# Loading the output projection's first operands inside the attention stage, and normalizing its last block later

### What is the reference?

```python
xn = _layernorm(x, axis=-1)
scores = jnp.einsum('bqkgd,bskd->bkgqs', q, k) * scale
scores = jnp.where(causal, jnp.finfo(scores.dtype).min, scores)
attn = jax.nn.softmax(scores, axis=-1)
out = jnp.einsum('bkgqs,bskd->bqkgd', attn, v)
out = out.reshape(B, S, N_EMBD)
return out @ Wo
...
x = x + attention(xn) + experts(xn)
```

### What does the change do?

The output weights `wo` and the first block of `att` are loaded by the sync engine during the last two groups, into buffers that are free by then (`w_hi` and `x_hi`, which the last group doesn't use). Their high and low parts are formed in the last group's steps 16 to 23, on ScalarE and VectorE, in pieces of 128 x 512. The last block of the last group is no longer inverted, multiplied and stored in the attention stage: VectorE inverts it after the output stage's fourth block, GpSimd multiplies it, and it is stored before the load of the last block, which contains it. The buffers and semaphores for this are kept over both stages.

```diff
             "w_in": [sem(f"wgu_in{q}") for q in range(NQ)], "x_in": [sem(f"xb_in{q}") for q in range(NQ)],
+            "wo_hi": w_hi[:, 0:KC * D].rearrange("p (k d) -> p k d", k=KC),
+            "wo_lo": w_hi[:, KC * D:2 * KC * D].rearrange("p (k d) -> p k d", k=KC),
+            "a_hi0": w_hi[:, 2 * KC * D:3 * KC * D].rearrange("p (k d) -> p k d", k=KC),
+            "a_lo0": w_hi[:, 3 * KC * D:4 * KC * D].rearrange("p (k d) -> p k d", k=KC), "a_in0": x_hi[:],
+            "wo_in": sem("wo_in"), "a_ld0": sem("a_ld0"), "w_hi_c": sem("w_hi_c"), "w_lo_c": sem("w_lo_c"),
+            "hi_first": sem("hi_first"), "lo_first": sem("lo_first"),
+            "att_out": sem("att_out"), "att_done": sem("att_done"), "rden_done": sem("rden_done"),
+            "den_done": sem("den_done"),
             "tok_in": sem("tok_in"), "base_out": sem("base_out"), "y_out": sem("yadd_out")}
...
         ones = sb("ones_b", [P, HD])
+        wo = sb("wo", [P, KC, D])
+        C0 = 16
         sps = ps("sps", [P, R, CH])
...
             att[n] for n in ("qk_in", "v_in", "c_in", "c_done", "m_done", "mred_done"))
...
+        att_out, att_done, rden_done, den_done = (car[n] for n in ("att_out", "att_done", "rden_done", "den_done"))
         s_done = sem("s_done")
...
         num_done = sem("num_done")
...
                     store(i, p, JC - 1)
-            for p in range(2):
-                for j in range(JC):
-                    store(BG // 2 - 1, p, j)
+            sp.dma_start(wo[:], t["w_o"].rearrange("(k p) n -> p k n", p=P)).then_inc(car["wo_in"], 16)
+            for j in range(JC):
+                store(BG // 2 - 1, 0, j)
+            sp.wait_ge(s_done, (BG - 1) * NU)
+            sp.dma_start(car["a_in0"].bitcast(F32), t["att"][0, :, :, 0:CH].rearrange("g p s -> p g s")
+                         ).then_inc(car["a_ld0"], 16)
+            for j in range(JC - 1):
+                store(BG // 2 - 1, 1, j)
...
                 group(bg, True)
-            normalize(BG - 1, JC - 1)
             pool.wait_ge(car["y_out"], 16 * E)
...
+                    if not nxt and C0 <= k < C0 + 2 * KC:
+                        n = (k - C0) % KC
+                        if k < C0 + KC:
+                            act.wait_ge(car["wo_in"], 16)
+                            act.wait_ge(s_done, (BG - 1) * NU)
+                            nc.scalar.activation(car["wo_hi"][:, n, :], wo[:, n, :], ACT.Copy).then_inc(car["w_hi_c"], 1)
+                        else:
+                            act.wait_ge(car["a_ld0"], 16)
+                            nc.scalar.activation(car["a_hi0"][:, n, :], car["a_in0"][:, n, :].bitcast(F32),
+                                                 ACT.Copy).then_inc(car["hi_first"], 1)
                     act.wait_ge(pv_done, bg * NK + k + 1)
...
                 for k in range(NK):
+                    if not nxt and C0 <= k < C0 + 2 * KC:
+                        n = (k - C0) % KC
+                        if k < C0 + KC:
+                            dve.wait_ge(car["w_hi_c"], n + 1)
+                            V.tensor_tensor(car["wo_lo"][:, n, :], wo[:, n, :], car["wo_hi"][:, n, :].bitcast(F32),
+                                            ALU.subtract).then_inc(car["w_lo_c"], 1)
+                        else:
+                            dve.wait_ge(car["hi_first"], n + 1)
+                            V.tensor_tensor(car["a_lo0"][:, n, :], car["a_in0"][:, n, :].bitcast(F32),
+                                            car["a_hi0"][:, n, :].bitcast(F32), ALU.subtract).then_inc(car["lo_first"], 1)
                     if nxt:
...
                             invert(bg - 1, JC - 1, part)
-                if not nxt:
-                    for part in range(NT):
-                        invert(bg, JC - 1, part)
...
-def stage_c(nc, t):
+def stage_c(nc, t, car):
...
-        wo = sb("wo", [P, KC, D])
-        wo_hi = sb("wo_hi", [P, KC, D], F32R)
-        wo_lo = sb("wo_lo", [P, KC, D], F32R)
-        a_in = two("a_in", [P, KC, CH])
-        a_hi = two("a_hi", [P, KC, CH], F32R)
-        a_lo = two("a_lo", [P, KC, CH], F32R)
+        wo_hi, wo_lo = car["wo_hi"], car["wo_lo"]
+        a_in = [car["a_in0"].bitcast(F32), sb("a_in1", [P, KC, CH])[:]]
+        a_hi = [car["a_hi0"], sb("a_hi1", [P, KC, CH], F32R)[:]]
+        a_lo = [car["a_lo0"], sb("a_lo1", [P, KC, CH], F32R)[:]]
+        num, den, rden, out = (car[n] for n in ("num", "den", "rden", "out"))
+        att_out, att_done, rden_done, den_done = (car[n] for n in ("att_out", "att_done", "rden_done", "den_done"))
+        LAST = BG * JC - 1
         NQ = 4
...
         ops = ctx.enter_context(nc.psum_tensor("cps", [P, 8, D], F32))
...
+        w_lo = car["w_lo_c"]
+        a_ld = [car["a_ld0"], sem("a_ld1")]
         y_ld = [sem(f"y_ld{q}") for q in range(NQ)]
...
                 a = a[ds(c // JC, 1), :, :, ds((c % JC) * CH, CH)].rearrange("o g p s -> (o p) g s")
-            sp.dma_start(a_in[p][:], a).then_inc(a_ld[p], 16)
+            sp.dma_start(a_in[p], a).then_inc(a_ld[p], 16)
...
                     c = NQ * i + q
+                    if not nxt and q == NQ - 3:
+                        sp.wait_ge(att_done, LAST + 3)
+                        sp.dma_start(t["att"][B - 1, NKV - 1, :, (JC - 1) * CH:S], out[LAST % 2]).then_inc(att_out, 16)
+                        sp.wait_ge(att_out, 16 * (LAST + 2))
                     if nxt or q < NQ - 2:
...
             sp.sem_inc(y_st[NQ - 1], 16)
-            load_att(sp, 0, 0)
-            sp.dma_start(wo[:], t["w_o"].rearrange("(k p) n -> p k n", p=P)).then_inc(w_in, 16)
             load_att(sp, 1, 1)
...
+        @block.gpsimd
+        def _(pool):
+            pool.wait_ge(rden_done, NT * (LAST + 1))
+            nc.gpsimd.tensor_tensor(out[LAST % 2], num[LAST % 2], rden[LAST % 2], ALU.mult).then_inc(att_done, 1)
+
         @block.scalar
...
                 act.wait_ge(o_done, NT * (NQ * i + q + 1))
-                nc.scalar.activation(a_hi[p][:], a_in[p][:], ACT.Copy).then_inc(hi_done, 1)
+                nc.scalar.activation(a_hi[p], a_in[p], ACT.Copy).then_inc(hi_done, 1)
...
+            act.sem_inc(hi_done, 1)
+
             def body(i, after=True):
                 for q in range(NQ):
-                    high(i, q)
+                    if q or after:
+                        high(i, q)
                     if q or after:
...
-            act.wait_ge(w_in, 16)
-            nc.scalar.activation(wo_hi[:], wo[:], ACT.Copy).then_inc(w_hi, 1)
             body(0, False)
...
             V = nc.vector
-            dve.wait_ge(w_hi, 1)
-            V.tensor_tensor(wo_lo[:], wo[:], wo_hi[:].bitcast(F32), ALU.subtract).then_inc(w_lo, 1)
+            dve.sem_inc(lo_done, 1)
...
                 dve.wait_ge(hi_done, c + 1)
-                V.tensor_tensor(a_lo[p][:], a_in[p][:], a_hi[p][:].bitcast(F32), ALU.subtract).then_inc(lo_done, 1)
+                V.tensor_tensor(a_lo[p], a_in[p], a_hi[p].bitcast(F32), ALU.subtract).then_inc(lo_done, 1)
...
-            low(0, 0)
-            with dve.Fori(0, NC // NQ - 1) as i:
-                body(i, True)
+            body(0, True)
+            dve.wait_ge(den_done, LAST + 2)
+            for part in range(NT):
+                cols = slice(part * P, (part + 1) * P)
+                V.reciprocal(rden[LAST % 2][:, cols], den[LAST % 2][:, cols]).then_inc(rden_done, 1)
+            with dve.Fori(0, NC // NQ - 2) as i:
+                body(i + 1, True)
             body(NC // NQ - 1, False)
...
             pe.sem_inc(o_done, 2 * NT)
-            pe.wait_ge(w_lo, 1)
+            pe.wait_ge(w_lo, KC)
+            pe.wait_ge(car["lo_first"], KC)
             with pe.Fori(0, NC // 2) as i:
...
             stage_b(nc, t, car, att)
-    stage_c(nc, t)
+        stage_c(nc, t, car)
     r = _run(nc, [arrays], core_ids=[0])
...
```

More of the change, by code:

```diff
@@ L1170, in stage_b @@
             att[n] for n in ("qk_in", "v_in", "c_in", "c_done", "m_done", "mred_done"))
-        att_out = sem("att_out")
+        att_out, att_done, rden_done, den_done = (car[n] for n in ("att_out", "att_done", "rden_done", "den_done"))
         s_done = sem("s_done")
@@ L1178, in stage_b @@
         num_done = sem("num_done")
-        den_done = sem("den_done")
-        rden_done = sem("rden_done")
-        att_done = sem("att_done")
         steps = [(j, kt, kt - JC * j) for j in range(JC) for kt in range(JC * (j + 1))]
```

### What does the profiler show before the change?

One profiled execution on the slowest core, in us unless ns is written; L12 is line 12 of the kernel. 1 busy time (PEld: TensorE's weight loads), 2 busy tenths in 40 slices (PEclk: granted clock), 3 DMA queues, 4 the chain that ended last, 5 costly groups with the idle time before them and its releaser, 6 DMA issues. The chain is left out here.

```text
span 3683.2 us, 56527 instructions
## 1 busy us (share of the span) xinstructions
PE 3554.5 (97%) x19856; PEld 2217.2 (60%) x19856; DVE 2357.4 (64%) x5384; ACT 1630.1 (44%) x3341; POOL 2086.6 (57%) x1604
## 2 busy tenths in 40 slices
PE   7999999999997999999999999999999999999699
PEld 5888788888874555555555555555555555554287
DVE  5555554554543455787787778778777877874144
ACT  3222222322321113666665656666565666656511
POOL 0343333332443223877787787778778777878700
PEclk9999999999998999999999999999999999999899
DMA  5333232332329994202211220221122022100176
GB/s 173 100 108 100 100 121 96 110 113 100 108 92 257 293 309 113 50 13 58 53 33 32 56 50 15 56 53 40 25 56 53 16 52 53 41 24 10 56 285 226
DMA packets 228172, 340.55 MB, mean 92 GB/s; under 512 B 65088, under 2 KB 75968, under 8 KB 227968
## 3 DMA queue, kind: packets, MB, share of 16 engines
q1 hardware_dynamic: 197232, 307.77, 27.4%
q0 software_dynamic: 17920, 12.82, 1.7%
q10 hardware_dynamic: 12816, 17.33, 1.3%
HBM read 217.15 MB, written 120.35 MB: 92 GB/s over the span
## 5 line engine op out<-in xcount | busy, mean ns | idle before, releaser
L1350 ACT ACTIVATE prb<-sps 128x512 f32<-128x512 f32 (+3 forms) x2560 | 1187.8, 539 | 753.6 <-PE sps L1448 722.7
L1373 DVE TENSOR_REDUCE mx<-mps 128x1 f32<-128x512 f32 x1440 | 939.9, 681 | 162.0 <-PE mps L1430 162.0
L1294 POOL TENSOR_TENSOR rows<-rows,prb 128x1024 f32<-128x1024 f32 x384 | 908.0, 2386 | 0.0
L388 POOL DMA_INDIRECT tab_s<-pay,slot x384 | 385.6, 1004 | 733.3 <-PE acc L738 419.0
L1376 DVE CUSTOM_DVE_ANT_0 mps<-mps,bias 128x256 f32<-128x256 f32 (+1 forms) x960 | 489.5, 523 | 212.1 <-PE mps L1430 211.9
L1462 PE MATMUL ops<-prb,vst 128*32 128x512 f32 (+3 forms) x5120 | 598.7, 539 | 4.4 <-POOL prb L1279 3.9
L1288 POOL TENSOR_TENSOR rows<-prb 128x1024 f32<-128x1024 f32 x192 | 453.5, 2383 | 149.2 <-ACT prb L1350 149.2
L1430 PE MATMUL mps<-x_lo,w_lo 96*128 96x512 f32 (+2 forms) x1280 | 488.5, 388 | 8.8 <-DVE mx L1373 3.3
L1448 PE MATMUL sps<-w_lo,x_lo 97*128 97x512 f32 (+2 forms) x1280 | 475.3, 392 | 17.6 <-ACT prb L1350 17.6
L1448 PE MATMUL sps<-w_hi,x_hi 97*128 97x512 f32 (+2 forms) x1280 | 482.9, 389 | 9.8 <-ACT prb L1350 8.0
L738 PE MATMUL acc<-x_hi,w_hi 128*128 128x512 f32 x1088 | 431.1, 396 | 9.6 <-DVE qk_lo L584 5.9
(11 more groups left out here) (169 smaller groups left out, 4147.1 us busy)
## 6 DMA issues: line engine op xcount, KB each, us to landing
wgu<-in_e_gu SPq DMA_DIRECT2D x24, 1408.0 KB, 6.9
rows<-in_x SPq DMA_DIRECT2D x16, 1024.0 KB
xn_s<-rows SPq DMA_DIRECT2D x16, 1024.0 KB, 5.1
y_sb<-in_x SPq DMA_DIRECT2D x16, 1024.0 KB
q_hi_s<-qk_hi SPq DMA_DIRECT2D x16, 1024.0 KB
q_lo_s<-qk_lo SPq DMA_DIRECT2D x16, 1024.0 KB
base<-y_sb SPq DMA_DIRECT2D x16, 1024.0 KB, 4.3
w_hi<-q_hi_s SPq DMA_DIRECT2D x64, 256.0 KB
```

What stands on the lines that cost most here:

```text
L388: nc.gpsimd.indirect_dma_start(t["tab"], bass.IndirectOffsetOnAxis(ap=slot[:, i, k:k + 1], axis=0), pay[:, i, k, :], None, bounds_check=E ...
L1294: nc.gpsimd.tensor_tensor(acc4, acc4, prb[:, (2 * n + pr) % RP], ALU.add).then_inc(add_done, 1)
L1350: nc.scalar.activation(prb[:, (2 * k + h // 2) % RP, h % 2, q0:CH], sps[:, (GROUP * k + h) % R, q0:CH], ACT.Exp, scale=SCALE).then_inc(exp ...
L1373: V.tensor_reduce(mx[:, h * NKT + qt, j:j + 1], mps[:, n % R, 0:wr], AX.X, ALU.max).then_inc(mred_done, 1)
```

### What were the times without the change?

| what | us |
|---|---|
| time, median of 3 (lowest, highest) | 3688.0 (3687.86, 3688.21) |
| profiled execution, its own time | 3685.0 |
| its span | 3683.2 |
| TensorE busy in the span | 3554.5 (97%) |
| GpSimd busy | 2086.6 (57%) |
| VectorE busy | 2357.4 (64%) |
| ScalarE busy | 1630.1 (44%) |
| TensorE, 3479 to 3500 us | 0.00 busy |
| TensorE, 3523 to 3600 us | 77.00 busy, 341 matmuls |

### Did it help?

About level: a run takes 0.37% less time than it did.

The changed kernel took 3674.05 us (median of 7 runs, 3671.94 to 3676.09) against 3688.0 us (median of 7, 3684.56 to 3692.27): ratio 0.9963, interval 0.9951 to 0.9974. It is faster by about 14 us, 0.4%; 3668.0 was predicted, and the range ended at 3673.5.

The account below looks back on a forecast made before the run. TensorE's 22.83 us of idle time ahead of the output stage was the removable cost; after it TensorE sets the end. 3688 - 20 (earlier start) - 1 (clock) + 1 (last group) gave 3668 us, range 3663.5 to 3673.5.

Parts of the forecast that it names:

- TensorE starts some 20 us earlier: Between attention and output stage: with the gap's work moved away, the first output matmul starts near 3480.5 instead of 3500.67 us.
- The second operand is ready when the first block ends.: Start of the output stage: second operand lands within 7 us, is split in 4.2 us, and is ready near 3491.5.
- the transfers did not bind: Strongest way to no gain: transfers bind the output stage's start, blocks one to three wait some 12 us; 3688.5 us in all.
- A shorter gap gives about 1 us of clock back.: Start of the output stage: of a loss near 2.7 us from 13 matmuls at clock 0.50, 1 us comes back.
- ScalarE's copies mostly fit into its idle time.: Last attention group: eight ScalarE copies of about 0.5 us mostly fit into its 0.60 us of idle time per step.
- What slips through of the copies, or what VectorE's eight subtractions take from GpSimd, is 1 us.: Last attention group: copies that slip through, or eight 0.57 us subtractions taking from busy GpSimd, move the end by 1 us.

### Why was the prediction right in its direction and wrong in its size?

The gain is the closed gap ahead of the output projection, and about 9 us of it were given back in the last attention group, where the eight moved subtractions on VectorE, each with both operands in SBUF, collided with GpSimd's additions. With the subtractions put behind the last denominators and everything else as changed, the stretch between the second and fourth block's denominators was back at 79.97 us (79.95 before the change, 89.04 after it). With the subtractions alone added to the kernel before it was 88.34.

- *TensorE starts some 20 us earlier, because the loads, copies, subtractions, inversion, product and store leave the gap; one to two microseconds remain.* Right, counted from the last denominators: its idle time fell from 22.83 to 1.94 us, and the first output matmul comes 0.80 us after the end of the last denominators' copy.
- *The second operand is ready when the first block ends.* Right: it arrived 5 us after its issue, was split at 3499.60, and TensorE went on without a break at about 3503.5. So the transfers did not bind: TensorE was busy for all of 3496 to 3503 us, at a DMA share of 1.04, and without a break for 160 us from its first output matmul on.
- *A shorter gap gives about 1 us of clock back.* The number came so, but by luck as far as the runs show: the output stage took 181.46 us from its first matmul instead of 182.53, and the granted clock in its first 6 us was 0.72 instead of 0.52. In the two kernels that left the gap as it was (the eight subtractions added to the kernel before, with both operands in SBUF or with one in PSUM), the clock there was 0.76 and 0.75, and the stage took 181.28 and 181.31 us. With a gap of 6.89 us, the subtractions put behind the last denominators, it was 0.54 and 182.43 us. So in these single profiled executions the length of the gap doesn't explain the clock after it.
- *ScalarE's copies mostly fit into its idle time.* They cost nothing that can be seen: with the eight copies and no subtractions in those steps that stretch is 79.97 us, though a copy took 0.65 us, not 0.5, a little longer than the 0.60 us of idle time.
- *What slips through of the copies, or what VectorE's eight subtractions take from GpSimd, is 1 us.* This step failed: it was 9.09 us. The size was priced by the subtractions' own duration, 0.57 us each, as if GpSimd lost a part of that at most. Three things were left out. First, a subtraction with both operands in SBUF can stand for a whole run of GpSimd's additions, 7.34 us for the first one, and whatever follows in VectorE's program stands with it. Here that was two reciprocals, for which GpSimd in turn waited 2.89 us. Second, taking turns costs GpSimd about 0.45 us per addition (2.81 instead of 2.36), on an engine that was busy 37.72 of 40 us and whose masks TensorE waits for. Together these put TensorE's masked product 5.48 us later. Third, TensorE stood still for 5.92 us and came back at a clock of 0.50 (1.2 GHz): groups of eight matmuls took 1.94 us instead of 1.07, and 3.59 us more were lost by the time the next block began. The first is not needed for a loss of this kind: with the eight subtractions alone added to the kernel before, GpSimd never waited for VectorE, and 7.21 us were lost by the third block's denominators, where the change lost 9.07.

The sum with the measured terms, 3688 - 20.9 - 1.1 + 9.1, is 3675.1 us; 3674.05 was measured. What forces the price is the second SBUF operand, not VectorE's time: with eight subtractions added to the kernel before in the same steps and one operand taken from PSUM, each took 0.69 us, the stretch between the denominators was 80.00 us, and the kernel ran in 3687.57 us, which can't be told from 3688; with both operands in SBUF it ran in 3693.63. In the profile before, VectorE's reciprocals, with one input, ran beside GpSimd's additions at no cost (9.38 us for four additions with or without them), and that was no evidence for an instruction with two.

### What carries over to other kernels?

Before work is moved under another engine's shadow, look at who runs beside it there, and with which operands: a VectorE instruction with two SBUF operands next to a GpSimd that never pauses is paid on both sides, and 0.57 us of work became 7.34, in one of the kernels tried even 25.45. The place that cost the group nothing was one where GpSimd had no more to do: there all eight took 4.9 us, though on the way to the output stage. Moving the subtractions only two steps later, behind the reciprocals that GpSimd waits for, took 7 of the 9 us off the last group; but as the subtractions alone cost 8.39 us with no reciprocal waited for, that place is not shown to be safe in general. A delay of an engine that feeds TensorE is to be priced with the clock: an idle time of 5.92 us was followed by 3.59 us more of loss, and one of 4.29 us, with the subtractions alone, by 3.64.

### What did the runs show of the hardware?

- VectorE and GpSimd did not share by turns in every case. In one order VectorE stood for several GpSimd additions that followed each other without a pause (7.34 us for one subtraction, 25.45 us for another) and GpSimd kept its 2.35 us per addition; after a pause of GpSimd, and from the start in the kernel with the subtractions alone, they alternated, at 2.7 to 2.85 us per addition. The Trainium skill, SBUF — State Buffer, section "SBUF: two separate sides", says that the pair of SBUF ports that the two share is held for one whole instruction and the other engine is blocked meanwhile; the traces agree that one engine blocks, but here the wait went over more than one instruction. What decides between the two cases was not tried.
- The deferred product in the output stage, beside VectorE's subtraction for the sixth block's operand, took 3.22 us on GpSimd instead of 1.29. There nobody waited for it; its store was issued at 3635.09.
